# Householder tridiagonalization: the sum of squares ahead of Q's update, and a reciprocal behind the new row

**Profile.** How to read it: one execution, slowest core, us unless ns; L and a number is a source line. 1 busy time by engine, 2 the same in 40 slices (tenths; PEclk the granted TensorE clock), 3 DMA queues, 4 the chain that set the end, 5 groups by cost and what they waited for, 6 DMA issues and landing times.

```text
span 477.5 us, 6395 instructions; the slowest of 8 cores (471.8 to 477.5 us)
## 1 busy us (share of the span) xinstructions
PE 244.1 (51%) x964; PEld 191.6 (40%) x964; DVE 426.2 (89%) x3283; ACT 158.8 (33%) x725; POOL 92.0 (19%) x167
## 2 busy tenths in 40 slices
PE   3345555565544444343333326588676400579983
PEld 1234444444332333232222223367666300467973
DVE  5999999999999999999999999997999999974365
ACT  1343443343444433332323233452333300004242
POOL 5222222222222222322222220000000000103201
PEclk9999999999999999999999999596897755568887
DMA  6500000000000000000000000000000000000001
GB/s 156 143 2 1 0 2 1 1 0 1 1 1 2 1 0 1 1 1 1 2 1 1 1 1 1 0 2 0 1 1 1 1 1 1 0 1 1 1 0 44
DMA packets 5149, 4.48 MB, mean 9 GB/s; under 512 B 466, under 2 KB 4084, under 8 KB 5108
## 3 DMA queue, kind: packets, MB, share of 16 engines
q1 hardware_dynamic: 5108, 4.08, 3.2%
HBM read 3.56 MB, written 0.52 MB: 9 GB/s over the span
## 4 chain that ended last, share of the span: by engine, by line
DVE 64%; PE 16%; POOL 10%; issue 5%; ACT 4%; POOLq 0%; DVEq 0%; ACTq 0%
POOL norm L418 9%; DVE xrow L826 6%; DVE hc L802 5%; DVE junk_v L819 5%; DVE hc L817 4%; PE bank L569 4%; DVE BQ L760 4%; PE bank L627 3%; DVE hc L811 3%; ACT junk_a L292 3%; DVE BQ L764 2%; PE bank L576 2%; DVE zt L788 2%; DVE upd L823 2%; DVE terms L1005 2%
## 5 line engine op out<-in xcount | busy, mean ns | idle before, releaser
L536 PE MATMUL bank<-BQ,prod 128*128 128x127 f32 (+62 forms) x252 | 86.9, 442 | 154.6 <-DVE zt L788 154.6
L536 PEld LDWEIGHTS bank<-BQ,prod 128*128 128x128 f32 x252 | 63.1, 311 | 182.9 <-DVE zt L788 181.8
L418 POOL TENSOR_TENSOR norm<-sumsq,half_col 128x1 f32<-128x1 f32 x126 | 72.7, 577 | 206.9 <-ACT junk_a L292 112.1
L294 ACT ACTIVATE junk_t<-xrow 128x126 f32<-128x126 f32 (+62 forms) x126 | 31.2, 247 | 79.3 <-DVE xrow L826 79.2
L569 PE MATMUL bank<-hid,WihT 128*128 128x128 f32 (+3 forms) x144 | 43.3, 463 | 12.3 <-DVE hid L901 10.6
L292 ACT ACTIVATE junk_a<-xrow 128x127 f32<-128x127 f32 (+62 forms) x63 | 17.8, 283 | 81.0 <-DVE xrow L826 79.9
L569 PEld LDWEIGHTS bank<-hid,WihT 128*128 128x128 f32 x144 | 32.4, 241 | 20.5 <-DVE hid L901 12.1
L325 ACT ACTIVATE gates<-bank,b_col 128x128 f32<-128x128 f32 (+3 forms) x72 | 27.4, 426 | 28.0 <-PE bank L576 22.1
L802 DVE SCALAR_TENSOR_TENSOR hc<-norm,hc,sumsq 128x1 f32<-128x1 f32 x126 | 27.7, 220 | 9.6 <-POOL norm L418 0.8
L764 DVE SCALAR_TENSOR_TENSOR BQ<-xrow,upd,BQ 128x127 f32<-128x127 f32 (+62 forms) x126 | 35.4, 281 | 0.0
L826 DVE SCALAR_TENSOR_TENSOR xrow<-xrow,hc,bank 128x127 f32<-128x127 f32 (+62 forms) x126 | 35.3, 280 | 0.0
(11 more groups left out here) (377 smaller groups left out, 675.8 us busy)
## 6 DMA issues: line engine op xcount, KB each, us to landing
xs<-in_x SPq DMA_DIRECT2D x2, 256.0 KB, 3.9
out<-wnat SPq DMA_DIRECT2D x4, 128.0 KB, 2.1
W_sb<-in_L_gnn_W SPq DMA_DIRECT2D x1, 192.0 KB, 3.5
Wqkv_sb<-in_L_gnn_Wqkv SPq DMA_DIRECT2D x1, 192.0 KB, 3.9
Wg_sb<-in_L_gnn_Wg SPq DMA_DIRECT2D x2, 64.0 KB
W_sb<-in_L_gnn_W SPq DMA_DIRECT2D x2, 64.0 KB, 2.5
adj_sb<-in_adj SPq DMA_DIRECT2D x1, 64.0 KB, 1.7
Wo_sb<-in_L_gnn_Wo SPq DMA_DIRECT2D x1, 64.0 KB, 2.5
```

The lines of the kernel that those rows point to most:

```text
L294: act.activation(junk_t[:, q + 1:N], xrow[k % 2][:, q + 1:N], ACT.Square, accum_out=tail[:, :])
L418: pool.tensor_tensor(norm2[:, :], sumsq4[:, :], half_col[:, :], ALU.pow).then_inc(norm_done, 1)
L536: pe.matmul(bank_y[k % 2][:, q:N], prod[:, z:z + 1].broadcast_to([N, N]), BQ[:, 0, q:N], start=True, stop=True)\
```

**Timings so far.**

| what | us |
|---|---|
| time, median of 3 runs | 475.78 (475.71 to 475.85) |
| the profiled execution: time | 479.35 |
| the profiled execution: span of the slowest core (core 1) | 477.5 |
| spans of the 8 cores | 471.8 to 477.5 |
| VectorE busy (share of the span) | 426.2 (89%) |
| TensorE matmul / weight load busy | 244.1 / 191.6 |
| ScalarE busy | 158.8 |
| GpSimd busy | 92.0 |
| L418, GpSimd's root, 126 times | 72.7 |
| first and last L781 (VectorE's sum of squares), 63 times | 157.5 and 286.4 |

**Reference program.**

```python
def _L1_gnn_ref(features, A, W1, b1, W2, b2):
    deg = jnp.sum(A, axis=0) + jnp.sum(A, axis=1) - jnp.diagonal(A)
    d_inv_sqrt = jnp.where(deg > 0, jax.lax.rsqrt(deg), 0.0)
    L = jnp.diag(deg) - A
    L_norm = d_inv_sqrt[:, None] * L * d_inv_sqrt[None, :]
    _, U = jnp.linalg.eigh(L_norm)
    agg = jnp.einsum('mn,bnd->bmd', U.T, features)
    h = jax.nn.relu(agg @ W1 + b1)
    out = h @ W2 + b2
    return jnp.einsum('nm,bmd->bnd', U, out)

x = _layernorm(x + _L0_gnn_ref(...))   # two graph convolutions, then LSTMs over windows
x = _layernorm(x + _L1_gnn_ref(x, adj, ...))
x = _layernorm(x + _L2_gnn_ref(...))   # three adjacency parts
x = _layernorm(x + _L3_gnn_ref(...))   # masked attention
```

**Change tried.** In a step with q >= 64 the VectorE instruction that sums the squares of the new row now stands ahead of the update of Q by the last step; before, it stood between the updates of Q and B. In every fourth step the reciprocal of the stored scale moves from between step_y and upd to behind the instruction that writes the next row. No instruction is added or removed.

```diff
@@ -774,13 +774,12 @@
                 gamma = gam_rep[:, k:k + 1]
                 beta = beta_big if rescale else inv_gam[:, k + 1:k + 2]
                 z = 2 if rescale else 1
-                if k > 0:
-                    at_Q = update_Q(before, k - 1)
                 if q >= SUMS_ON_VECTOR:
                     v.wait_ge(x_ready, k + 1)
                     v.scalar_tensor_tensor(AU[:, q:N], x_q, 4.0, x_q, ALU.mult, ALU.mult, accum_out=sumsq4[:, :])\
                         .then_inc(sumsq_done, 1)
                 if k > 0:
+                    at_Q = update_Q(before, k - 1)
                     update_B(before, k - 1)
                     v.wait_ge(hh_own, at_Q)
                 else:
@@ -817,13 +816,13 @@
                 at_diff = own(v.scalar_tensor_tensor(diff, BQ[:, :, q], beta, prod[:, 0:2], ALU.mult, ALU.subtract))
                 v.wait_ge(hh_own, at_pivot)
                 at_step = own(v.scalar_tensor_tensor(junk_v[:, q:N], y, minus_c, x_q, ALU.mult, ALU.mult, accum_out=step_y))
-                if k % RESCALE == RESCALE - 2:
-                    own(v.reciprocal(gam_rep[:, k + 1:k + 2], inv_gam[:, k + 1:k + 2]))
                 v.wait_ge(hh_own, at_diff)
                 v.scalar_tensor_tensor(upd[:, :], diff, -1.0, minus_c.broadcast_to([N, 2]), ALU.mult, ALU.mult)\
                     .then_inc(upd_ready, 1)
                 v.wait_ge(hh_own, at_step)
                 v.scalar_tensor_tensor(nxt[:, q:N], x_q, step_y, y, ALU.mult, ALU.add).then_inc(x_ready, 1)
+                if k % RESCALE == RESCALE - 2:
+                    own(v.reciprocal(gam_rep[:, k + 1:k + 2], inv_gam[:, k + 1:k + 2]))
```

**Effect.** Change in run time: +1.3%.

| kernel | median, us | ratio to before (95% interval) |
|---|---|---|
| before | 475.81 (475.71 to 475.97, 4 runs) | |
| after the change | 482.18 (482.10 to 482.39, 4 runs) | 1.0134 (1.0119 to 1.0149) |

The account below looks back on a forecast made before the run. VectorE was taken to carry the reduction in 126 nearly back-to-back steps, with GpSimd's root in each; 475.8 + 1.0 (norm's use) + 0.6 (y) - 0.6 (reciprocal) gave 476.8 us, range 474.6 to 478.8.

Parts of the forecast that it names:

- The delay itself: In a 58-column step the sum of squares starts 0.32 us behind the new row, everything from B's update on 0.13 later.
- The step that failed: Before the norm's use (L802), half_turned's instruction (L797) would end last, making L802 0.06 us later: 1.0 us over short steps.
- The matmul's result y: y moves 0.13 us later, so L817 waits a few hundredths more in short steps: 0.2 to 1.5 us lost.
- The reciprocal: Leaving the stretch ahead of the new row gains 0.02 us in 31 steps, 0.6 us; 0.07 in 15 long-row steps covered.
- The sum: Whole forecast: 475.8 + 1.0 + 0.6 - 0.6, about 476.8 us, slightly slower.
- The strongest other way: Norm alone releases L802, y has room: 63 steps gain 1.9 us, reciprocal 0.6, giving 473.3 us; chance of faster 0.23.

**Why the prediction was wrong.**

The forecast was 476.8 us, slightly slower; 482.18 was measured (475.81 before), outside its range of 474.6 to 478.8. The direction held, and so did the delay from which the forecast started; the step on what that delay meets did not, nor did the gain of the reciprocal. The short steps, 63 with q of 64 and more, lost 5.6 us and the long rows 0.8.

**Main cause.** In the 63 short steps the sum of squares stands directly behind the instruction that writes the row it reads. VectorE starts an independent instruction 0.19 us behind a new row of 58 columns but this one only after 0.31, and since it works in order, everything behind it, from B's update on, starts some 0.13 us later. With this reordering alone the kernel took 5.8 us more (481.30 against 475.47); with the same order but a sum over a constant tile, which needs no new row, it took 2.0 us less (473.52). So the wait for the new row is what costs, not Q's later place. The gain on the other side of the scale was small: before, the norm was waited for in 40 of the 63 steps, 2.3 us in sum. 63 times 0.13 is 8.2, less 2.3 is 5.9 us; the trace has 5.6 for the short steps.

**The delay itself.** That the sum would start 0.32 us behind the new row and the rest 0.13 later was forecast, and the trace shows 0.31 and 0.13.

**The step that failed** is the one on what ends last in front of the use of the norm: that the instruction which needs both the norm and half_turned (a small VectorE result) could start 0.15 + 0.04 us behind the start of half_turned's instruction, so that it would move by 0.06 us and, as rows shrink, by nothing, 1.0 us in sum. It starts 0.27 us behind it, and it moved by 5.7 us in sum. In the 58-column step of the kernel before, the gap was 0.26 with the norm already there 0.11 us earlier (173.97 against 174.08), so VectorE's own chain ended last there already and nearly all of the 0.13 us had to pass through; in 23 of the 63 steps it was so, and they moved by 0.10 to 0.14 us. In the other 40 the norm did end last, but by 0.04 to 0.07 us only, and they still moved by 0.06 to 0.08. The rows of the kernel before showed it, had the root's row been set beside them. The reason for 0.27 is the waits: the one on half_turned is a queue entry of its own and the one on the norm is carried by the instruction. With the two swapped for the short rows the gap fell to 0.18 us and the change cost 4.0 us instead of 6.4. The Trainium skill, "Perfetto Trace Analysis", section "Per-instruction lifecycle", says that an instruction of VectorE with a wait is pushed into a wait queue while the sequencer reads on, whereas an instruction for the sequencer alone is waited for in the sequencer, before the next is fetched. The 0.08 to 0.09 us between the two orders agree with that: the traces have the wait of its own as an entry that begins 0.04 us behind the result and is over 0.05 to 0.06 us before the instruction starts. The fetch itself is in no row.

**The matmul's result y** was to cost another 0.2 to 1.5 us. It cost nothing: from the use of the norm to the instruction that needs y it is 0.40 us before and after (0.41 and 0.42 on average over the short steps). The norm's user moved by nearly as much as y. Only with the swapped waits, where that user came earlier, did y hold the instruction that needs it, to 0.46 us.

**The reciprocal** was to gain 0.6 us, with its 0.07 us in 15 long-row steps covered by the wait for the norm. The gain is there, 0.5 us: over the 31 steps that it leaves, the new row starts 0.32 instead of 0.34 us behind the instruction that accumulates its step. But the 0.07 us are not covered: VectorE's chain ends last there too (in a row of 89 columns the norm's user still starts 0.20 us behind the small instruction ahead of it, before and after), those 15 steps lose 1.0 us and the long rows together 0.8. In short rows it does fit, but for 0.01 us, into the idle time behind the new row, as forecast, and the steps take the same 136.5 us with and without its move. Moved alone, it costs 1.7 us (477.17 against 475.47).

**The sum** had 1.0 us for the use of the norm, 0.6 for y and -0.6 for the reciprocal. The trace has 5.6 for the short steps, with nothing from y, and 0.8 for the reciprocal in the long rows: 6.4 us.

**The strongest other way** was that the norm alone releases its user and y has room, for 473.3 us. Room for y was there, the rest was not: the norm released its user in 40 of the 63 short steps before, and in none after the change.

**What to carry to other kernels.**

Before an instruction is moved to feed another engine sooner, add up what is really waited for on that engine's result: here 2.3 us, which bounds the gain (the kernel whose early sum waited for nothing gained 2.0). An in-order engine pays for a dependent neighbour in all that comes behind it, so keep an independent instruction between the writer of a row and its first reader; the Trainium skill, "VectorE: DVE Perf Modes", section "Rules for kernel authors", advises to minimize the number of chained instructions, not of semaphores, and here the number was the same while one wait's place cost 5.8 us. And where an instruction waits for two things, let it carry the wait that is satisfied last; here the other order cost 0.08 us a time.

**What the runs showed of the hardware.**

GpSimd's power of one half (L418, the root that gives the norm) takes 0.55 us in all but one of the short steps after the change, but 0.56 to 0.64 in 34 of the 63 before. There it starts within 0.03 us of zt, VectorE's product with Q, and one of the two seems to give way. Two neighbouring steps of the kernel before, the first a rescaling one, whose zt has a third input:

```profile
193.31 0.55 POOL L418 TENSOR_TENSOR norm<-sumsq,half_col 128x1 f32<-128x1 f32 x1 [1.61 <-DVE AU L781]
193.33 0.26 DVE L788 SCALAR_TENSOR_TENSOR zt<-BQ,gam_rep,xrow 128x48 f32<-128x48 f32 x1
```

```profile
195.49 0.62 POOL L418 TENSOR_TENSOR norm<-sumsq,half_col 128x1 f32<-128x1 f32 x1 [1.63 <-DVE AU L781]
195.50 0.20 DVE L788 SCALAR_TENSOR_TENSOR zt<-BQ,xrow 128x47 f32<-128x47 f32 x1
```

Outside of rescaling steps it goes so. From the row of 64 columns down to the one of 56 the root keeps its 0.55 us, and the next VectorE instruction starts 0.16 us behind zt, where it is 0.13 to 0.14 after the change, with the root 0.2 us earlier. From the row of 55 columns on it starts 0.13 us behind zt, as after the change, and the root takes 0.64; the surplus of 0.09 shrinks with the row to nothing. In rescaling steps the root keeps 0.55. The Trainium skill, "SBUF — State Buffer", section "SBUF: two separate sides", says that GpSimd and a VectorE instruction with two SBUF inputs share a pair of ports which one of them holds for its whole instruction while the other is blocked; the trace agrees that one of the two takes longer, as far as start times on GpSimd can be trusted, but the surplus of 0.09 us is less than the 0.20 that zt is shown with. An estimate from the trace, the smaller of the root's surplus and the wait for the norm in each step, puts 1.4 of the 2.3 us that the norm was waited for down to this. The earlier sum did away with it, to no use. That is read from the traces alone; no run isolated it.
